# Moving a score quarter and two table products within the head loop of a disentangled attention kernel

## What was changed

On TensorE the scores of quarter 1 are issued right behind those of quarter 0, ahead of the context product. The second pair of table products moves from quarter 1 to quarter 2, behind that quarter's transposes. ScalarE's copies of the tables follow the same order.

```diff
@@ TensorE, body(b, last) @@
                 for hh in range(NH):
                     n, m = NH * b + hh, hh + LEAD
+                    scores(n, hh, 0)
+                    scores(n, hh, 1)
+                    if not early(b, hh, TURN + GH):
+                        k, at = (hh - TURN) % GH, hh - TURN - (hh - TURN) % GH - GH
+                        context(n - TURN - k - GH, b - 1 if at < 0 else b, at % NH // GH, k)
                     for t in range(QT):
-                        scores(n, hh, t)
-                        if t == 0 and not early(b, hh, TURN + GH):
-                            k, at = (hh - TURN) % GH, hh - TURN - (hh - TURN) % GH - GH
-                            context(n - TURN - k - GH, b - 1 if at < 0 else b, at % NH // GH, k)
+                        if t >= 2:
+                            scores(n, hh, t)
                         if not early(b, hh, TURN):
                             turn(n - TURN, (hh - TURN) % NH, t)
-                        if t < 2 and not (last and m >= NH):
-                            for part in (2 * t, 2 * t + 1):
+                        if t % 2 == 0 and not (last and m >= NH):
+                            for part in (t, t + 1):
                                 tables(n + LEAD, b + m // NH, m % NH, part)
```

## The program it belongs to

```python
scores = jnp.einsum('bhqd,bhkd->bhqk', q, k) / scale
rel = _log_bucket(ids[:, None] - ids[None, :], BUCKETS, MAXREL)
...
c2p = jnp.einsum('bhqd,hpd->bhqp', q, pos_k)
c2p = jnp.take_along_axis(c2p, c2p_idx, axis=-1) / scale
p2c = jnp.einsum('bhkd,hpd->bhkp', k, pos_q)
p2c = jnp.take_along_axis(p2c, p2c_idx, axis=-1)
p2c = jnp.swapaxes(p2c, -1, -2) / scale
scores = scores + c2p + p2c
probs = jax.nn.softmax(scores.astype(jnp.float32), axis=-1).astype(q.dtype)
ctx = jnp.einsum('bhqk,bhkd->bhqd', probs, v)
```

## Where the time went without the edit

| | |
|---|---|
| median of 3 runs | 4814.31 us (4813.92 to 4815.64) |
| span of the profiled execution | 4812.8 us |
| PE (TensorE matmul) busy | 4458.1 us, 93% |
| PEld (TensorE weight load) busy | 3211.4 us, 67% |
| DVE (VectorE) busy | 3474.9 us, 72% |
| ACT (ScalarE) busy | 2667.1 us, 55% |
| POOL (GpSimd) busy | 1843.6 us, 38% |
| DMA, mean over the span | 320 GB/s |

### One profiled run, no edit

One profiled execution on the slowest core, in us unless ns is written; L12 is line 12 of the kernel. 1 busy time (PEld: TensorE's weight loads), 2 busy tenths in 40 slices (PEclk: granted clock), 3 DMA queues, 4 the chain that ended last, 5 costly groups with the idle time before them and its releaser, 6 DMA issues. The chain is left out here.

```text
span 4812.8 us, 91190 instructions
## 1 busy us (share of the span) xinstructions
PE 4458.1 (93%) x29638; PEld 3211.4 (67%) x30068; DVE 3474.9 (72%) x9116; ACT 2667.1 (55%) x5083; POOL 1843.6 (38%) x4431
## 2 busy tenths in 40 slices
PE   6999999599999999999999999999999997883599
PEld 5777777367777677776777766776777675773466
DVE  3333333289988888898888988898988886776511
ACT  1222222267777777777777777777777773441121
POOL 1222222244444444444444444444444442330032
PEclk9999999799999999999999999999999998885599
DMA  5888888899999999999999999999999995662033
GB/s 166 279 282 280 280 279 281 266 399 392 396 392 391 392 393 393 392 394 393 393 392 393 395 392 391 394 390 396 391 394 392 391 385 183 213 205 84 9 93 83
DMA packets 684018, 1540.33 MB, mean 320 GB/s; under 512 B 50211, under 2 KB 286163, under 8 KB 683475
## 3 DMA queue, kind: packets, MB, share of 16 engines
q1 hardware_dynamic: 674646, 1523.26, 85.7%
q0 software_dynamic: 6144, 8.52, 1.0%
q10 hardware_dynamic: 2816, 3.41, 0.3%
HBM read 753.82 MB, written 781.21 MB: 319 GB/s over the span
## 5 line engine op out<-in xcount | busy, mean ns | idle before, releaser
L985 ACT ACTIVATE a_probsT<-a_ps_m_t 128x512 f32<-128x512 f32 x2048 | 1228.2, 607 | 827.5 <-PE a_ps_m_t L925 827.5
L1047 DVE CUSTOM_DVE_ANT_1 a_scored<-a_ps_m_s,a_bias 128x512 f32<-128x512 f32 x2048 | 1399.1, 683 | 293.2 <-PE a_ps_m_s L916 281.3
L925 PE MATMUL a_ps_m_t<-a_ident,a_scored 128*128 128x128 f32 x8192 | 1257.0, 276 | 0.5 <-ACT a_probsT L985 0.5
L925 PEld LDWEIGHTS a_ps_m_t<-a_ident,a_scored 128*128 128x128 f32 x8192 | 935.2, 141 | 433.2 <-DVE a_scored L1054 431.2
L979 ACT ACTIVATE a_skew_in<-a_ps_m_tab 128x512 f32<-128x512 f32 x2048 | 1128.2, 618 | 66.0 <-PE a_ps_m_tab L902 37.8
L1054 DVE TENSOR_SCALAR a_scored<-a_scored,a_top_of 128x512 f32<-128x512 f32 x2048 | 1038.7, 527 | 0.0
L871 POOL TENSOR_SCALAR_AFFINE_SELECT a_bias<-a_bias 128x128 f32<-128x128 f32 (+2 forms) x2560 | 975.0, 407 | 35.1
L862 POOL COPY a_bias<-a_high 128x128 f32<-128x128 f32 (+1 forms) x1024 | 360.5, 381 | 1568.3 <-DMA a_bias<-d_skew 1568.3
L916 PE MATMUL a_ps_m_s<-a_ident,a_bias 128*128 128x128 f32 x5120 | 895.2, 273 | 21.6 <-ACT a_skew_in L979 0.2
L916 PEld LDWEIGHTS a_ps_m_s<-a_ident,a_bias 128*128 128x128 f32 x5120 | 688.9, 141 | 177.8 <-issue 1.0
L902 PE MATMUL a_ps_m_tab<-a_tabs,a_stack 128*128 128x256 bf16 x4096 | 709.6, 276 | 77.2 <-DMA a_ident<-in_ident 31.2
(11 more groups left out here) (192 smaller groups left out, 3545.7 us busy)
## 6 DMA issues: line engine op xcount, KB each, us to landing
d_skew<-a_skew_in SPq DMA_DIRECT2D x512, 1024.0 KB, 8.5
a_bias<-d_skew SPq DMA_DIRECT2D x512, 896.0 KB, 9.5
a_stack<-d_stack SPq DMA_DIRECT2D x256, 512.0 KB, 9.9
p_xt<-in_xT SPq DMA_DIRECT2D x31, 2048.0 KB, 10.5
d_stack<-p_extra SPq DMA_DIRECT2D x64, 512.0 KB, 3.2
d_ctx<-a_ctx_sb SPq DMA_DIRECT2D x128, 256.0 KB, 8.9
d_stack<-p_part_q SPq DMA_DIRECT2D x64, 384.0 KB, 2.8
d_stack<-p_part_k SPq DMA_DIRECT2D x64, 384.0 KB, 3.4
```

The costliest lines, as they stand in the source:

```text
L925: mm = pe.transpose(m_t[:, k % 2, t * P:(t + 1) * P], scored[:, hh % SCORED, t, k * P:(k + 1) * P], ident[:])
L985: nc.scalar.activation(turned_at(hh // GH, hh % GH, k), m_t[:, k % 2], ACT.Exp, scale=SCALE).then_inc(turned, 1)
L1047: nc.vector.tensor_tensor_reduce(split(scored[:, hh % SCORED, t]), split(m_s[:, t % 2]), extra, 1.0, -3.0e38, ALU.add, ALU.max, top_of[:, ...
```

## Measured

Run time stayed within half a per cent, up by 0.37%.

| | |
|---|---|
| kernel before, on the same chip | 4813.92 us median of 7 (4797.03 to 4817.76) |
| changed kernel | 4829.75 us median of 7 (4820.28 to 4837.59) |
| ratio to before | 1.0037, 95% interval 1.0023 to 1.005 |
| span of the profiled execution | 4828.0 us (before: 4812.8) |

The changed kernel is slower by 0.37%, and the interval holds that clear of no change. (The ratio is estimated over the single runs; the quotient of the two medians is 1.0033.) All of it lies in the attention stage: from the first bias addition to the last it took 3040.2 us before and 3055.0 us after. Between 1500 and 3500 us the kernel before handled 336 heads and the changed one 334, so a head went from 5.95 us (2000/336) to 5.99 us.

What follows compares the result with a forecast made beforehand. TensorE, VectorE, the DMA queue and the tables' loop through DRAM all run close to 5.95 us per head. Loss 0.22 less gain 0.17 is 0.05 us, times 512 heads 25 us: 4838 us, range 4750 to 4895.

Steps and rivals of the forecast that it cites:

- the other side: Sync queue's table read: queued bytes decide its landing, later issue costs nothing, TensorE's wait is won, 4735 us; faster 0.34.
- TensorE's wait for the table copies ends: TensorE before the second pair of table products: half of 0.35 us taken as real, 0.17 us per head, 87 us gained.
- A period much under 5.95 us may not be had: Attention stage's DMA queue: packets fill 101.9% of its engines' time, so a much shorter head period may be out of reach.
- The sync queue loses its slack and the read leaves later: Sync queue: later table write uses up some 0.9 us of slack; the read leaves about 0.5 us later than its buffer allows.
- The fill's added wait costs 0.22 us per head: VectorE's fill behind GpSimd and the late read: about 1.3 us missing once in four heads, less slack, 0.22 us per head.

## Looking back

### Why the prediction was right in its outcome and not in its working

The main cause first. The change slows the kernel because the scores of quarter 1 now stand ahead of the context product: they wait for VectorE's last addition of the head before, and TensorE stands with them. With only the context product put back ahead of them, the kernel took 4804.43 us (0.9973 of before) instead of 4829.75 us (1.0037). What the change wins elsewhere on TensorE is real but was not collected, since the table transfers through DRAM hold the stage: the moved tables alone took 4808.45 us (0.9981), and only with about 5.6% of the stage's bytes left out did they show their gain (4717.01 us, against 4796.11 us of the kernel before with the same bytes left out).

- **Direction and size.** Forecast 4838 us, measured 4829.75 us, slower by 0.37%. The forecast was the small difference of two larger terms, a gain of 0.17 us per head that was not collected and a loss of 0.22 us that was put on the wrong wait. That they left nearly the right sum was luck. The 0.22 us was also not worked out: no line gives the slack that was taken off. And for the other side, 87 us off 4814 us would be 4727 us, not 4735 us.
- **TensorE's wait for the table copies ends, worth 87 us if nothing else holds.** Right in size. The weight loads' wait fell from 118.4 to 19.0 us in 2000 us, the table products kept TensorE busy 78.7 us less (0.15 us per head, where half of the wait, 0.17 us, had been taken), and with fewer bytes the moved tables gained 79 us. With all bytes and the tables moved alone, the weight loads still waited 77.3 us.
- **A period much under 5.95 us may not be had, since the DMA engines' time is filled.** The limit was there and carried more than the half sentence it was given. With the tables moved, and the context product ahead of quarter 1's scores, the DMA rate stayed at 392 to 393 GB/s and a head at 5.95 us, and the waits for landings grew instead. With the tables moved alone VectorE's fill waited 218.5 us instead of 18.0 us, and ScalarE for the table writes 203.9 us instead of 7.9 us. The reason that was given is not shown: the queue's packets filled 101.9% of the engines' time at 393 GB/s, but also 97.0% at 349 GB/s, so that share doesn't tell a full engine. What the trace does show full is ScalarE's loop through its two table buffers: with the tables moved alone, four copies and the landing of the write took two heads of 5.95 us but for 0.09 us of slack (0.78 us before). The Trainium skill, "HBM Reference", section "Specifications (TRN2)", gives about 358 GB/s as a core's share and about 425 GB/s for a core that streams alone. The 393 GB/s of this single core lie between the two.
- **The sync queue loses its slack and the read leaves later.** Seen, and by more than forecast: its 264.2 us of waiting for VectorE ahead of the read are gone, and the read left 0.93 us after the addition that frees its buffer, where it had left 0.17 us after it (means from 1500 to 3500 us; 0.5 us had been forecast). But with the tables moved alone it left 0.87 us after it and nothing was lost. And I treated the read as the only tight way through that queue. Issuing the read ahead of the write made the changed kernel 11.0% longer (5367.55 us; 1.1142/1.0037) and the kernel before 15.4% longer (5554.46 us), because the write then landed late and ScalarE's buffers came free late.
- **The fill's added wait costs 0.22 us per head.** This is the step that failed. The wait did grow, from 18.0 to 139.6 us in 2000 us, or 0.36 us per head ((139.6 - 18.0)/334). But the price was put on the wrong thing: with the tables moved alone the fill waits 218.5 us, more than in the changed kernel, and the kernel is 0.2% faster than before. As I read it, VectorE's wait reaches the end only where TensorE stops with it.
- **What the sum left out: the scores ahead of the context product.** I had no term for it. In the changed kernel the weight loads of the scores wait 93.5 us for VectorE and the matmuls 24.7 us; with the context product first, the matmuls wait 0.2 us. Of the 27.9 us that the changed kernel's matmuls stand idle there for any reason, 25.2 us lie at quarter 1, the one that was moved. The order costs 0.64% with all bytes (1.0037/0.9973) and 1.6% with fewer (0.9892/0.9739). The Trainium skill, "TensorE: Matmul & The Clock Gate", section "Part 3: Packing small matmuls — row/col tiling", part "The mechanism", states that matmuls are strictly first in, first out; the trace agrees, with the context product starting at 2006.81 us, 0.64 us after scores that had waited 0.37 us (2006.17).
- **The other side: the later issue costs nothing and 4735 us are reached.** Its first half nearly held, as the moved tables alone show no loss, and their gain was not won either. Its second did not with all bytes: no form came under 4804.43 us. With fewer bytes two forms passed it, at 4717.01 and 4698.5 us.

What stays open: the fewer bytes also shorten the queue's issuing of the stack loads, so the runs don't separate the DMA engines' rate from that. Nor do they separate the rate from the landing time: fewer bytes also let the table write land in 7.4 us instead of 8.4 us with the tables moved alone, so both changed together. And the scores moved without the tables cost 7.6% (5183.86 us), since quarter 1's scores no longer cover ScalarE's copies; the two parts can only be judged together.

### What to carry to other kernels

In an engine that runs in order, put work whose inputs are ready ahead of work that must wait: here 1.05 us of context product per head, put back ahead of the scores, took 0.64% off. When a fix removes a wait, look whether the stage's DMA rate stays where it was while the waits for landings grow; if so, take bytes out in a trial run before judging the fix. Don't add up the waits of an engine that others don't stop for.

### What the runs showed of the hardware

- How long a transfer takes to land went with the rate at which all of them move, as long as the queue kept its order. The 896 KB read landed in 7.2 us at 349 GB/s, 7.9 us at 373, 8.9 us at 378, 9.2 to 9.3 us at 383 to 385, and 9.5 to 10.2 us at 390 to 393 GB/s. The order counts too: with the read issued right ahead of the table write, the read took 8.7 us at only 330 GB/s, and the 1024 KB write 10.7 us, more than at any other rate. The share of the engines' time that the packets fill hardly tells any of this: it was 97.0% at 349 GB/s, 97.2% at 330 and 101.9% at 393 GB/s.
- An issuing queue that waits for one transfer's condition holds back the later ones. In the kernel before, with the read issued ahead of the write, the write left 2.06 us after its last copy instead of 0.03 us. Exchanging these issues, with the same bytes, made the changed kernel 11.0% and the kernel before 15.4% longer, more than anything else that was tried.
- A wait of the weight loads can be free, or cost more than the matmuls' idle time tells. In the kernel before, 285.8 us before the transposes were put down to VectorE, where the loads only stood behind the streaming context product and the matmuls never waited. But the 118.4 us before the table products came with only 4.7 us of idle matmuls, and the busy time of these matmuls fell from 709.6 to 630.9 us when most of that wait was gone.
